# Expert routing done block by block, with all twelve low halves of the first expert's weights made on GpSimd ahead of the gathers

### What does this kernel compute?

```python
x = x + tanh(g_xattn) * attention(layernorm(x), ctx, ctx)   # 16 heads of 16, 77 keys
h = layernorm(x, ln_g, ln_b)                                # 4096 tokens
logits = h @ Wr                                             # 7 routed experts
top_vals, top_idx = top_k(logits, 2);  gates = softmax(top_vals)
idx = top_idx.T.reshape(-1)              # all first choices, then all second choices
onehot = one_hot(idx, 7)
pos = sum(cumsum(onehot, axis=0) * onehot, -1) - 1          # slot within the expert
keep = pos < CAPACITY                                       # 732 slots for each expert
xe[idx, pos] = h[tok]                                       # dropped where not keep
ye = (silu(xe @ W1) * (xe @ W3)) @ W2                       # 256 -> 1024 -> 256
routed[tok] += ye[idx, pos] * gates * keep
out = x + tanh(g_ffn) * (routed + (silu(h @ W1s) * (h @ W3s)) @ W2s)
```

### What does the change do?

Every block now routes itself. After its logits, VectorE chooses its experts (`choose`) and adds up how many tokens of earlier tiles each expert has (`r_cum`, carried from block to block); TensorE counts (`count`); in the next period VectorE makes positions and one-hots (`slots`), GpSimd makes the values under them (token number, high and low half of the gate), and TensorE places eight tiles (`place`) whose result VectorE adds to a table in SBUF. Second choices are numbered from the last slot down, as their base isn't known before the end; `table` overlays the two parts. The one-hots are of the type that TensorE reads in one pass. The twelve low halves of the first expert's weights, made in one step on GpSimd at the start of the routing before, are now made there in three groups of four, and the last two groups stand between the last block's one-hot values and the gathers. The wait for the stored outputs moves from ahead of the experts on VectorE to the first expert output, and the first expert's transposes are in two halves among the last `down` steps.

```diff
 def period(do, b):
     nxt("keys")
+    if not b.at(1):
+        do("slots", f)
     do("scores", b, 0)
+    if b.at(1):
+        do("count", f)
+        do("counted", f)
+        do("slots", f)
     do("scores", b, 1)
...
     up(0)
...
+    do("place", f)
     do("attention_hi", b)
...
     do("logits_T", b)
     down(3)
+    do("choose", b)
...
     nxt("stack_maxima")
+    do("count", b)
     down(6)
     do("last_hidden", f)
+    do("counted", b)
...
 def last_period(do, b):
+    do("slots", f)
     do("scores", b, 0)
     do("scores", b, 1)
     up(0)
+    do("place", f)
...
     do("logits_T", b)
-    do("choose", 0)
+    do("choose", b)
+    do("first_pieces", 0)
     down(4)
     down(5)
     up(7)
+    do("count", b)
+    do("counted", b)
     down(6)
     do("last_hidden", f)
-    do("choose", 1)
+    do("slots", b)
+    do("first_pieces", 1)
     down(7)
     do("shared_out", f)
-    for k in range(NF):
+    up(0, b)
+    do("place", b)
+    do("first_pieces", 2)
+    do("table")
+    for k in range(1, NF):
         up(k, b)
-        if k == 0:
-            do("count")
-        if k == 1:
-            do("slots")
-        do("place", k, 0)
+        if k == NF - 1:
+            do("first_tokens", 0)
         if k >= 2:
             down(k - 2, b)
-        do("place", k, 1)
-        if k == TABLE_AT:
-            do("table")
     do("last_hidden", b)
-    do("first_tokens")
     down(NF - 2, b)
+    do("first_tokens", 1)
     down(NF - 1, b)
     do("shared_out", b)
...
 # GpSimd
+        def split_pieces(part):
+            for n in range(part * 4, part * 4 + 4):
                 m, j = n // 4, n % 4
                 cols = slice(j * PIECE, (j + 1) * PIECE)
                 pool.wait_ge(sig["wsplit_hi"], 4 * NSTEP0 + n + 1)
                 pool.tensor_tensor(W1_[:, 1, m, cols], stage[matrix(Turn(0, 0), m)[0]][:, cols],
                                    W1_[:, 0, m, cols].bitcast(F32), ALU.subtract).then_inc(sig["wsplit_lo"], 1)
...
 # VectorE
+        def choose(b):
...
+            for c in range(2):
+                if c == 1:
+                    do(dve.scalar_tensor_tensor(out=fl(r_lg[:, :, :]), in0=fl(r_oh[:, 0]), scalar=-3e38,
+                                                in1=fl(r_lg[:, :, :]), op0=ALU.mult, op1=ALU.add))
+                do(dve.tensor_reduce(r_m[:, c], r_lg[:, :, :], AX.X, ALU.max))
+                do(dve.tensor_tensor(r_tmp[:, :, :], r_lg[:, :, :], bc(r_m[:, c]), ALU.is_equal))
+                do(dve.tensor_tensor(r_tmp[:, :, :], r_tmp[:, :, :], em8, ALU.mult))
+                do(dve.tensor_reduce(r_i[:, c], r_tmp[:, :, :], AX.X, ALU.min))
+                do(dve.tensor_tensor(r_oh[:, c], em8, bc(r_i[:, c]), ALU.is_equal))
+            st.did(dve.tensor_tensor(r_d[:, :], r_m[:, 1], r_m[:, 0], ALU.subtract))
+            now, after = r_cum[b.c], r_cum[1 - b.c]
+            for t in range(TT - 1):
+                do(dve.tensor_tensor(now[:, :, t + 1], now[:, :, t], r_oh[:, :, t], ALU.add))
...
 # TensorE
+        def count(b):
+            pe.wait_ge(sig["r_onehots"], b.n + 1)
+            o = bank[count_bank(b)][:, 0:NASSIGN * E]
+            pe.matmul(o, lower[:, :], r_oh.rearrange("p c t e -> p (c t e)"), start=True, stop=False)
+            pe.matmul(o, mones[:, :], r_cum[b.c].rearrange("p c t e -> p (c t e)"), start=False, stop=True)\
+              .then_inc(sig["r_counts"], 1)
...
+        def place(b):
+            pe.wait_ge(sig["oh_row"], b.n + 1)
+            pe.wait_ge(sig["oh_val"], 3 * (b.n + 1))
+            rows, vals = one_hot_rows(b), one_hot_values(b)
+            for c in range(2):
+                for t in range(TT):
+                    mm = pe.matmul(bank[place_bank(b)][0:RT, c * NVAL:(c + 1) * NVAL], rows[:, c * TT + t],
+                                   vals[:, c, t].rearrange("p k s -> p (k s)"), start=(t == 0), stop=(t == TT - 1))
+            mm.then_inc(sig["placed"], 1)
```

More of the change, by code:

```diff
@@ L56 @@
 NQST = 13
-XE_BANK = (1, 3, 4, 5)
+XE_BANK = (3, 4, 5, 4)
 XT_AT = (6, 8, 10, 12)
-OHB = 4
-OHV = 8
-TABLE_AT = 4
+NCHOOSE = 15
+NSLOTS = 10
+NASSIGN = 2 * TT
+NVAL = 3 * NSL
 NSTEP0 = WCOLS // PIECE
@@ L102, in first_period @@
     do("stack_maxima", b)
+    do("route_const")
     do("queries", n)
@@ L118, in first_period @@
     do("first_scores", n)
+    do("logits", b)
+    do("logits_T", b)
+    do("choose", b)
     do("norm", n.next())
@@ L285, in feature_at, with count_bank, place_bank @@
     return h // 8 * P + column_tile(p, w) + place_in_tile(p) * DH
[L288 to L292, removed]
+def count_bank(b):
+    return 7 if b.at(0) else 4
+def place_bank(b):
+    return 5 if b.at(NB - 1) else 3
 def max_banks(b, t):
@@ L438, in build @@
     zscr = nc.dram_tensor("z_scratch", (T, D), F32).ap()
[L441 to L465, removed]
+    r_lg, r_tmp = sb("logits", [P, TT, E]), sb("route_tmp", [P, TT, E])
@@ new lines, in build @@
+    r_em8 = sb("expert_minus_8", [P, E])
+    r_oh = sb("one_hots", [P, 2, TT, E])
+    r_cum = [sb("counts_before0", [P, 2, TT, E]), sb("counts_before1", [P, 2, TT, E])]
+    r_m, r_i = sb("top_values", [P, 2, TT]), sb("top_experts", [P, 2, TT])
+    r_d, r_e2 = sb("top_difference", [P, TT]), sb("top_ratio", [P, TT])
+    r_g, r_gl = sb("gates", [P, 2, TT]), sb("gates_lo", [P, 2, TT])
+    r_gh = sb("gates_hi", [P, 2, TT], F32R)
+    r_tok = sb("token_numbers", [P, 2, TT])
+    r_inc = sb("positions_by_expert", [P, NASSIGN, E])
@@ new lines, in build, with one_hot_rows @@
+    r_reach = sb("steps_reached", [P, NASSIGN, NR - 1])
+    r_pos, r_ge, r_hi, r_lo = (sb(f"slot_{n}", [P, NASSIGN]) for n in ("position", "steps", "column", "row"))
+    r_iota = sb("row_numbers", [P, P])
+    r_steps = sb("step_bounds", [P, NR - 1])
+    r_slot = sb("slot_numbers", [P, NR])
+    r_mask = sb("second_choices", [P, E, NR])
+    r_tab = sb("table_parts", [P, 2, 3, NSL])
+    def one_hot_rows(b):
+        return ar(96, NASSIGN, RT) if b.at(NB - 1) else \
+            gT[:, 0, 2:4].rearrange("p a n -> p (a n)")[:, 0:NASSIGN * RT].rearrange("p (n r) -> p n r", n=NASSIGN)
@@ L766, in route_const, with onehot_values @@
                                    W1_[:, 0, m, cols].bitcast(F32), ALU.subtract).then_inc(sig["wsplit_lo"], 1)
[L768 to L779, removed]
+        def onehot_values(b):
+            wide = lambda v: v.unsqueeze(3).broadcast_to([P, 2, TT, NSL])
+            v = one_hot_values(b)
+            pool.wait_ge(sig["oh_column"], b.n + 1)
+            if b.at(0):
+                pool.wait_ge(sig["r_const"], 8)
+            pool.wait_ge(sig["tok_next"], b.n)
+            pool.tensor_tensor(v[:, :, :, 0], v[:, :, :, 2].bitcast(F32), wide(r_tok[:, :, :]), ALU.mult)\
+                .then_inc(sig["oh_val"], 1)
+            pool.wait_ge(sig["gates_ready"], b.n + 1)
+            apart(pool)
+            pool.tensor_scalar(r_gh[:, :, :], r_g[:, :, :], 1.0, None, ALU.mult).then_inc(sig["gate_parts"], 1)
+            pool.wait_ge(sig["gate_parts"], b.n * 2 + 1)
+            pool.tensor_tensor(r_gl[:, :, :], r_g[:, :, :], r_gh[:, :, :].bitcast(F32), ALU.subtract)\
+                .then_inc(sig["gate_parts"], 1)
+            pool.tensor_tensor(v[:, :, :, 1], v[:, :, :, 2].bitcast(F32), wide(r_gh[:, :, :].bitcast(F32)), ALU.mult)\
+                .then_inc(sig["oh_val"], 1)
+            pool.wait_ge(sig["gate_parts"], b.n * 2 + 2)
+            pool.wait_ge(sig["oh_val"], b.n * 3 + 2)
+            pool.tensor_tensor(v[:, :, :, 2], v[:, :, :, 2].bitcast(F32), wide(r_gl[:, :, :]), ALU.mult)\
+                .then_inc(sig["oh_val"], 1)
+            pool.tensor_scalar(r_tok[:, :, :], r_tok[:, :, :], float(N), None, ALU.add).then_inc(sig["tok_next"], 1)
         def gather(e):
@@ L793, in _ @@
         token_blocks(pool, {"norm": norm, "scores": attention_lo, "stack": stationary_values, "norm2": norm2,
-                            "choose": route_const, "slots": onehot_values, "table": first_gather})
+                            "route_const": route_const, "first_pieces": split_pieces, "slots": onehot_values,
+                            "table": first_gather})
         for c in range(2):
@@ L937, in xe_hi, with first_pieces, gate_exps @@
                            bias=lnb[:, k:k + 1], scale=lng[:, k:k + 1]).then_inc(sig["xe_hi"], 1)
-        def first_pieces(k):
-            for n in range(3 * k, 3 * k + 3):
+        def first_pieces(part):
+            for n in range(4 * part, 4 * part + 4):
                 split_piece(Turn(0, 0), n)
[L944 to L954, removed]
+        def gate_exps(b):
+            act.wait_ge(sig["r_onehots"], b.n + 1)
+            act.wait_ge(sig["gates_ready"], b.n)
+            act.activation(r_e2[:, :], r_d[:, :], ACT.Exp).then_inc(sig["rexp_done"], 1)
         def store_last(b):
@@ L960, in store_last, with first_tokens @@
                 act.dma_start(out_rows[b.n], x1[b.c]).then_inc(out_stored[b.c], 16)
-        def first_tokens():
-            for g in range(4):
+        def first_tokens(half):
```

(129 more changed lines are left out.)

120 lines of the change are left out of this document (32 added, 88 removed).

### What does the profiler show before the change?

The page is one execution under the profiler, slowest core; times in us unless marked ns, Lnnn a source line. Parts: engine busy times, 40 slices in busy tenths (PEclk is TensorE's granted clock), DMA queues, the critical chain, the costliest instruction groups (busy, mean ns, idle before and its releaser), DMA issues. The chain is left out here.

```text
span 962.8 us, 14724 instructions
## 1 busy us (share of the span) xinstructions
PE 873.4 (91%) x5420; PEld 743.6 (77%) x5420; DVE 588.8 (61%) x1125; ACT 387.0 (40%) x711; POOL 316.2 (33%) x243
## 2 busy tenths in 40 slices
PE   4777999999999999999996877999999999999991
PEld 3533585876858778586775767999999999999991
DVE  5555666857667586674769735656565656666440
ACT  3343335345254442534434013535454535454330
POOL 5162102112021120200135362182828374653333
PEclk8875799999999999999998897999999999999996
DMA  7442041311414013131024011243443433431111
GB/s 190 101 131 59 11 110 33 92 30 36 110 33 108 14 38 104 33 88 34 23 97 144 1 39 49 88 94 92 92 104 86 110 78 74 104 80 15 16 19 19
DMA packets 97291, 66.90 MB, mean 69 GB/s; under 512 B 57910, under 2 KB 84716, under 8 KB 97240
## 3 DMA queue, kind: packets, MB, share of 16 engines
q1 hardware_dynamic: 43624, 55.40, 20.7%
q0 software_dynamic: 53088, 10.30, 7.8%
q10 hardware_dynamic: 528, 0.52, 0.2%
HBM read 37.38 MB, written 14.27 MB: 54 GB/s over the span
## 5 line engine op out<-in xcount | busy, mean ns | idle before, releaser
L1316 PE MATMUL bank<-split_operands 128*128 128x366 f32 (+4 forms) x1148 | 386.4, 337 | 17.9 <-DVE split_operands L995 10.1
L1317 PE MATMUL bank<-split_operands 128*128 128x366 f32 (+4 forms) x1148 | 381.1, 332 | 0.0
L1318 PE MATMUL bank<-split_operands 128*128 128x366 f32 (+4 forms) x1148 | 380.8, 332 | 0.0
L1316 PEld LDWEIGHTS bank<-split_operands 128*128 128x128 f32 (+1 forms) x1148 | 218.6, 190 | 36.5 <-issue 13.0
L1318 PEld LDWEIGHTS bank<-split_operands 128*128 128x128 f32 (+1 forms) x1148 | 218.0, 190 | 12.3
L1317 PEld LDWEIGHTS bank<-split_operands 128*128 128x128 f32 (+1 forms) x1148 | 218.9, 191 | 10.3 <-issue 0.2
L807 POOL DMA_INDIRECT out<-float_data,scatter_now x42 | 125.8, 2996 | 183.1 <-DVE float_data L1277 96.6
L1297 DVE TENSOR_TENSOR hidden<-bank,float_data 128x366 f32<-128x366 f32 x112 | 60.5, 540 | 115.7 <-PE bank L1318 115.6
L981 ACT ACTIVATE float_data<-bank 128x366 f32<-128x366 f32 x112 | 53.5, 478 | 116.0 <-PE bank L1318 110.4
L978 ACT CAST split_operands<-hidden 128x366 fp32r<-128x366 f32 x112 | 55.7, 497 | 76.1 <-DVE hidden L1297 76.1
L1530 PE MATMUL bank<-split_operands 128*128 128x256 f32 x256 | 76.9, 301 | 8.6 <-DVE split_operands L1116 8.6
(11 more groups left out here) (144 smaller groups left out, 1064.9 us busy)
## 6 DMA issues: line engine op xcount, KB each, us to landing
float_data<-in_L_ffn_W SPq DMA_DIRECT2D x21, 1024.0 KB
split_operands<-split_operands SPq DMA_DIRECT2D x96, 128.0 KB, 2.3
float_data<-in_x SPq DMA_DIRECT2D x8, 512.0 KB, 4.9
z_scratch<-float_data SPq DMA_DIRECT2D x8, 512.0 KB, 3.2
out<-float_data SPq DMA_DIRECT2D x7, 512.0 KB, 2.8
split_operands<-split_operands SPq DMA_DIRECT2D x8, 192.0 KB, 3.8
float_data<-in_L_ffn_W1s SPq DMA_DIRECT2D x2, 512.0 KB, 4.2
split_operands<-k_scratch SPq DMA_DIRECT2D x24, 38.5 KB, 1.9
```

The source lines that it names most:

```text
L1316: pe.matmul(o, lhs[0], rhs[0], start=first, stop=False)
L1317: pe.matmul(o, lhs[0], rhs[1], start=False, stop=False)
L1318: return pe.matmul(o, lhs[1], rhs[0], start=False, stop=last)
```

### How long did it take before?

| what | value |
| --- | --- |
| median of 3 runs | 962.42 us |
| profiled execution: its time, its span | 964.5 us, 962.8 us |
| mean granted TensorE clock | 0.944 |
| busy over the span: TensorE, VectorE, ScalarE, GpSimd | 873.4, 588.8, 387.0, 316.2 us |
| 230 to 330 us (block loop): TensorE, VectorE, GpSimd busy | 96.75, 68.33, 10.60 us |
| 230 to 330 us: granted clock | 0.98 |
| first gather of a token, start in the chain that ended last | 559.56 us |
| the same chain at 553.43 us: 32 placing matmuls (L1546) | 3.61 us |
| last step of that chain before the first expert's transposes: wait for the gather's DMA | 569.93 us, 5.89 us long |

### Faster or slower?

The edit saved 2.8% of the run time.

The changed kernel takes 934.75 us (median of 4 runs, 934.1 to 935.65), beside 961.96 us for the kernel before in the same comparison: ratio 0.9718, 95% interval 0.9701 to 0.9735, so 27 us less. The profiled executions took 964.5 and 934.1 us, with spans of 962.8 and 932.4 us.

A forecast was written before the change was run, and what follows sets the result against it. TensorE sets the pace, over 96% busy in the loop, losing time only at the routing. Idle -20, clock -8, old placing -14, new placing +10, counting +5, VectorE delays +8: together -19, so 943 us, 8 in 10 between 928 and 960.

The forecast's parts named there:

- 20 us of idle time: Routing stretch after the last block's logits: TensorE's idle time falls from 24 to 4 us, -20 us.
- 8 us of clock: Same stretch: TensorE's granted clock comes back near 1.0 on some 60 us of work, -8 us.
- 14 us of placing matmuls: Same stretch: the 128 placing matmuls at 0.113 us each leave it, -14 us.
- its added terms: Costs added per block: placing +10, counting +5, VectorE's short dependent operations showing up at TensorE +8 us.
- 4 us of idle time: End of routing: the shared expert's some 40 us of TensorE work covers most of halves, gathers and landing; 4 us stay idle.
- placing 10: TensorE, block by block: 64 single-pass placing matmuls at an estimated 0.15 us, +10 us.
- counting 5: TensorE, block by block: 32 counting passes, +5 us.
- VectorE's delays 8: Blocks: of some 7.5 us of short VectorE operations, an estimated 1 us per block shows at TensorE, +8 us.
- The rival: Block loop: VectorE holds TensorE up 5 us in each of seven blocks, +35 for +8, about 975 us; slower 0.13.
- the prediction's 84%: Block loop: VectorE's busy share rises from 68% to about 84% with the added routing.

### Why was the prediction right, and where its sum was off?

**The main cause.** The kernel is 27 us faster (934.75 in place of 961.96 us) because the routing of seven of the eight blocks left the one stretch in which TensorE had to wait for it. From the last block's logits to the second expert's first transposes the trace shows 75.9 us in place of 117.5: TensorE's idle time there fell from 25.8 to 8.1 us, and its busy time by 23.8 us, with fewer placing matmuls and a mean granted clock of 0.96 in place of 0.88. The block loop pays 11.0 us for it. The experts after the stretch take 353 us in both. (These are the profiled executions, which lie some 3 us further apart than the medians.)

**The side parts are the smaller share.** The change also placed in one pass and moved VectorE's wait for the stored outputs behind the first expert matmuls. These two alone, in the kernel before, gave 955.55 us (ratio 0.9931, 0.9907 to 0.9955), about 7 us; the wait alone, put back in the changed kernel, cost 5 us (939.91 us). The other 20 us come with routing block by block and with the first expert's transposes set in two halves among the last shared-expert steps. These two weren't tried apart. With the side parts alone TensorE still waited 4.4 us for the gather and 8.5 us for VectorE. And the halving isn't what ended the wait for the gather: in the changed kernel GpSimd is done with the first expert's six gathers at 541.4 us, the data is there some 5 us later (an estimate, from a median of 5.3 us from issue to landing in that stretch), and the first transposes run at 553.66 us, beside steps of the shared expert.

**The stretch was sized well.** The prediction took 20 us of idle time, 8 us of clock and 14 us of placing matmuls from it, 42 us; less the last block's eighth of its added terms, some 3 us, that is 39, and the trace shows 41.6. The detail was off. It left 4 us of idle time for a gather that lands late. The gather wasn't waited for at all; 8.1 us of idle time stayed, and 4.6 us of it came from a cause that the prediction had missed: VectorE's short table operations took 1.1 to 1.3 us each beside GpSimd's low halves, and the low half that TensorE needed was queued behind them. The kernel before showed that already: when it chose experts, the product of two tiles of 224 columns in SBUF took 1.36 us beside the halves, where the reductions of as many columns took 0.39. With the halves moved behind the first gather the table operations took 0.19 to 0.29 us, but then another VectorE operation was held for 9.33 us, and the time was 932.91 us, not clearly apart from 934.75. So having all low halves on GpSimd ahead of the gathers is no source of the gain, and a few microseconds at most are to be had from their place.

**The loop was the term mis-sized.** The prediction added 23 us for eight blocks (placing 10, counting 5, VectorE's delays 8), some 20 of them ahead of the stretch; 11.0 were measured there, 1.6 us a period. Two terms were too large. TensorE's own placing and counting was put at 1.9 us a block and adds 1.3 us of busy time to a period: eight placing matmuls take 0.81 us in the seventh block and 1.05 us in the last, 0.10 to 0.13 us each, not 0.15. VectorE's delays were put at 1 us a block: TensorE's new wait for VectorE is 0.7 us a period, and an older wait for a DMA became 0.4 us shorter at the same time, so that its idle time rose by 0.3 us only. What the prediction hadn't counted on is that idle places take work in: with TensorE's counting and placing done twice, 1.0 us more of busy time lengthened a period by 0.5 us, and the idle time in five fell from 10.1 to 7.4 us. With 2.2 us of VectorE's work taken out, a period shortened by 0.6 us. So neither engine alone owns the 1.6 us.

**The rival was one dose away.** The way to a slower kernel was that VectorE, which does its operations one after the other, holds TensorE up by 5 us a block. At the change's own routing it doesn't, though the work is what the prediction took it to be (7.5 us a block; the traces show 7.5 us more busy time a period): VectorE had idle places to put it in. Before, it waited 13.3 us in four periods for the attention sums alone; after, its position and one-hot operations fill that place and no such wait is left there. But with 8.1 us more a period the kernel took 998.71 us, 10.6 us more a period: 7.2 us of idle time at TensorE and 3.4 us of slower matmuls at a lower clock. The mechanism was real, and its price, once it sets in, higher than the 5 us put on it. The busy share could not tell: VectorE's is 68% before, 79% after (the prediction's 84% was miscounted, as 7.5 us in 59 are 13 points), and 79% again with the extra work, since the period grows with it. The prediction was right by an amount of slack that it had not read, and that is used up now, at least at the two places of the queue where the extra work stood; other places were not tried.

### What carries over to other kernels?

Work that needs only one block's data belongs in that block's period: what a serial tail costs is its waits and the clock that they take down, and what a loop charges is only what doesn't fit its idle places. Read the slack from those places, by what an engine waits for before each operation, not from its busy share: the first 7.5 us on VectorE cost at most 1.6 us a block here, the next 8.1 cost 10.6. Where VectorE combines two tiles in SBUF while GpSimd works from SBUF too, count even a short VectorE operation about as long as the GpSimd operation beside it, or longer, and keep it off the chain to TensorE.

### What did the runs show of the hardware?

In the changed kernel, VectorE operations with two inputs in SBUF, and those with one input and a constant, took 1.00 to 1.27 us while GpSimd subtracted 512-column pieces of 1.26 us each back to back; without these beside them the same took 0.19 to 0.29 us. A reduction in a like place (L1189 at 504.12 us) took 0.18, and an operation with one of its two inputs in PSUM 0.19. With the halves moved behind the first gather, a 512-column subtraction was recorded for 9.33 us in place of 0.69, through about seven such pieces. The Trainium skill, "SBUF — State Buffer", section "Who interferes with whom", says that a VectorE instruction with two SBUF inputs contends with a GpSimd instruction that reads SBUF, and that reductions never contend on this chip; for these two kinds the traces agree. The Trainium skill, "SBUF — State Buffer", section "Summary: rules for kernel authors", says that the second of the two to issue blocks "until the first finishes". The 9.33 us go beyond that: the wait lasted through several GpSimd instructions, and the trace has the held operation start 0.04 us ahead of the first of them (536.99 against 537.03 us).

TensorE's granted clock fell after a pause. Around the 4.6 us stall of the changed kernel (windows, with the granted clock third from the end):

```profile
520.00:525.00 5.00, 5.00 (x23) 4.12 (x23) 4.86 (x6) 0.74 (x2) 5.00 (x5) 1.00 0.14 50
525.00:530.00 5.00, 0.44 (x2) 0.01 (x1) 4.86 (x8) 0.00 (x0) 4.77 (x5) 0.90 0.61 210
530.00:535.00 5.00, 4.97 (x18) 4.49 (x19) 2.55 (x4) 1.73 (x3) 4.40 (x3) 0.50 0.75 236
535.00:540.00 5.00, 5.00 (x28) 4.30 (x27) 1.38 (x2) 1.26 (x3) 4.09 (x4) 0.92 0.25 71
```

After the pause the clock stood at 0.50, 1.2 of 2.4 GHz, for some 5 us. Matmuls of 256 columns (L1571 to L1573) started every 0.21 us there and every 0.12 us from 537 us on, those of 512 columns (L1352 to L1354) every 0.43 in place of 0.23: about 2.5 us more for a stall of 4.6 us (an estimate: 12 of the one kind at 0.09 us and 7 of the other at 0.20).
